# Routing the last batch in two halves, and making row targets inside their own expert block

### What does this kernel compute?

```python
    xf = x.reshape(-1, C)                       # 4096 tokens, C = 256
    logits = xf @ Wg                            # 8 experts
    top_w, top_i = jax.lax.top_k(logits, 2)
    top_w = jax.nn.softmax(top_w, axis=-1)
    one_hot = jax.nn.one_hot(top_i, 8, dtype=xf.dtype)
    combine = jnp.einsum('nk,nke->ne', top_w, one_hot)
    h = jnp.einsum('nc,ech->enh', xf, W1)       # hidden width 512
    g = jnp.einsum('nc,ech->enh', xf, W2)
    y = jnp.einsum('enh,ehc->enc', jax.nn.silu(h) * g, W3)
    out = jnp.einsum('enc,ne->nc', y, combine)
```

### What was edited?

The last batch is chosen, ranked and written in two parts, one for each of its groups (`ROUTES`, `ROUTE_AT`): group 6 in `middle(8)` and group 7 in `middle(9)`, eight indirect DMAs each. For that the logits of group 6 are made earlier: their transposes ahead of the last linear attention, their matmuls and the copy inside it. SyncE loads the weights of blocks 0 and 1 as soon as the table of blocks is there, and waits for the scatters only ahead of the first rows; in every block the rows are now loaded behind W3. ScalarE and VectorE split the weights of the first blocks ahead of the rows. The regions in the split buffer are placed anew. `row_targets(k)` is made in block k behind `hidden(k, 3)`, where it was made for block k+1 at the end of block k. In the diff `choose` and `find_places` are cut to the waits; elsewhere in them each operand of all eight tiles is sliced to `tiles`.

```diff
--- before.py
+++ after.py
@@ -78,6 +78,9 @@
     ROWS = TRASH + (NBK - TOP * B * S // BLK + 1) * BLK
     BLANKS = ROWS // P
     RW = E + 4
+    ROUTES = [(b, slice(0, T)) for b in range(B - 1)] + [(B - 1, slice(g * TG, (g + 1) * TG)) for g in range(G)]
+    ROUTE_AT = {2 * b + 3: b for b in range(B - 1)}
+    ROUTE_AT.update({NG + g: B - 1 + g for g in range(G)})
     RESULTS = (TOP + 1) * B * S + BLK
     assert ROWS % P == 0 and BLANKS <= B * H0 * S // P
 
@@ -250,14 +253,14 @@
         xrow = [at(24 + 2.125 * s, 2, RW) for s in range(2)]
         yrow = [at(28.5 + 2 * s, 2, E) for s in range(2)]
         silu = [at(36 + i, BLK) for i in range(2)]
-        W12_hi = [at(16 * s, 2 * C, HID, space=split) for s in range(2)]
-        W12_lo = [at(16 * s + 8, 2 * C, HID, space=split) for s in range(2)]
-        W3_hi = [at(32 + 8 * s, HC, E, space=split) for s in range(2)]
-        W3_lo = [at(36 + 8 * s, HC, E, space=split) for s in range(2)]
-        x_hi = [at(48 + 2 * s, C, BLK, space=split) for s in range(2)]
-        x_lo = [at(52 + 2 * s, C, BLK, space=split) for s in range(2)]
-        G_hi = [at(56 + i, BLK, space=split) for i in range(HC)]
-        G_lo = [at(60 + i, BLK, space=split) for i in range(HC)]
+        W12_hi = [at(48 * s, 2 * C, HID, space=split) for s in range(2)]
+        W12_lo = [at(48 * s + 8, 2 * C, HID, space=split) for s in range(2)]
+        W3_hi = [at(40 - 8 * s, HC, E, space=split) for s in range(2)]
+        W3_lo = [at(44 - 8 * s, HC, E, space=split) for s in range(2)]
+        x_hi = [at(16 + 2 * s, C, BLK, space=split) for s in range(2)]
+        x_lo = [at(20 + 2 * s, C, BLK, space=split) for s in range(2)]
+        G_hi = [at(24 + i, BLK, space=split) for i in range(HC)]
+        G_lo = [at(28 + i, BLK, space=split) for i in range(HC)]
 
         blocks_of = at(33, NX, NX)
         nblk = at(33.5, NX)
@@ -534,10 +537,13 @@
                     sp.wait_ge(s_w3_lo, k - 1)
                 sp.dma_start(W3s[s], W3[e].rearrange("(c p) n -> p c n", p=P)).then_inc(s_w3[s], 16)
 
+            def weigh_block(k, s, wait):
+                e = block_weights(k, s, wait)
+                block_out_weights(k, s, e, wait)
+
             def fetch_block(k, s, wait):
-                e = block_weights(k, s, wait)
+                weigh_block(k, s, wait)
                 block_rows(k, s, wait)
-                block_out_weights(k, s, e, wait)
 
             sp.wait_ge(s_modrow, 1)
             for l in range(2):
@@ -557,10 +563,12 @@
             sp.wait_ge(s_afree, 16 * (B + 1))
             for n in range(-1, NG + 1):
                 middle(n)
+            sp.wait_ge(s_table1, 1)
+            weigh_block(0, 0, False)
+            weigh_block(1, 1, False)
             sp.wait_ge(s_scat, B * TOP * T * 16)
-            sp.wait_ge(s_table1, 1)
-            fetch_block(0, 0, False)
-            fetch_block(1, 1, False)
+            block_rows(0, 0, False)
+            block_rows(1, 1, False)
             for b in range(B):
                 sp.dma_start(XF[b], res_dram[b]).then_inc(s_fin_in, 16)
             for b in range(B):
@@ -699,13 +707,14 @@
                         pool.wait_ge(s_p1sb, n * 2 * TG + 2 * j + 2)
                         nc.gpsimd.tensor_tensor(T1[:, j, :], T1[:, j, :], bqkvu_row[:, :], ALU.add).then_inc(s_t1, 1)
                     nc.gpsimd.drain()
-                if n >= 2 and n % 2 == 1:
-                    b = (n - 2) // G
-                    if b == 0:
+                if n in ROUTE_AT:
+                    e = ROUTE_AT[n]
+                    b, tiles = ROUTES[e]
+                    if e == 0:
                         pool.wait_ge(s_blank, 16 * BLANKS)
-                    pool.wait_ge(s_place, b + 1)
+                    pool.wait_ge(s_place, e + 1)
                     for k in range(TOP):
-                        for j in range(T):
+                        for j in range(T)[tiles]:
                             u = k * T + j
                             nc.gpsimd.indirect_dma_start(routed_dram[:, :],
                                                          bass.IndirectOffsetOnAxis(place[:, u:u + 1], 0),
@@ -993,7 +1002,7 @@
                 elif c == 0:
                     pe.wait_ge(s_spk, 2 * n + 2)
                     if n >= 2:
-                        pe.wait_ge(s_logit_sb, n - 1)
+                        pe.wait_ge(s_logit_sb, n - 1 if n < NG - 1 else n)
                         if n % 2 == 1:
                             pe.wait_ge(s_place, n // 2)
                 last = mm(bank[2 + c][:, :], kT[t % 3][:, c, :], qexps[t % 2][:, c, :, :].rearrange("p h n -> p (h n)"),
@@ -1025,6 +1034,8 @@
                 for j in range(TG + 1):
                     if j + 1 < TG:
                         linear_a(n, j + 1)
+                    if j == 0 and n == NG - 1:
+                        logit_sums(n - 1)
                     if j < TG:
                         linear_b(n, j, 0)
                     if j >= 1:
@@ -1036,38 +1047,57 @@
 
             def logits(n):
 
+                logit_rows(n)
+                logit_sums(n)
+
+            def logit_rows(n):
+
                 if n + 3 < NG:
                     pe.wait_ge(s_at[0], (n + 4) * TG)
+                elif n == NG - 2:
+                    pe.wait_ge(s_p1sb, NG * 2 * TG)
                 else:
                     pe.wait_ge(s_at[1], min(n + 2, NG) * TG)
                 for c in range(C):
                     transpose_norm(n, 3, H3[n % 4], c)
+
+            def logit_sums(n):
+
                 pe.wait_ge(s_hT[3], n * C + C)
                 pe.wait_ge(s_spk, 2 * min(n + 2, NG - 1) + 1)
+                if n == NG - 2:
+                    pe.wait_ge(s_logit_sb, n)
                 for j in range(TG):
                     for c in range(C):
                         last = mm(bank[2][:, j * NX:(j + 1) * NX], hT3[:, c, j * P:(j + 1) * P], Wg_sb[:, c, :],
                                   start=(c == 0), stop=(c == C - 1))
                 last.then_inc(s_logit, 1)
 
-            def ranks(b):
-
-                pe.wait_ge(s_onehot, b + 1)
+            def ranks(e):
+
+                b, tiles = ROUTES[e]
+                start, end = tiles.start, tiles.stop
+                pe.wait_ge(s_onehot, e + 1)
                 pe.wait_ge(s_spk, min(2 * (b * G + 4), 2 * NG))
-                mm(bank[3][:, 0:T * NX], before[:, :], chosen[:, :, :].rearrange("p t x -> p (t x)"),
+                if b == B - 1:
+                    pe.wait_ge(s_em, NG * TG * C)
+                    pe.wait_ge(s_place, e)
+                mm(bank[3][:, start * NX:end * NX], before[:, :], chosen[:, tiles, :].rearrange("p t x -> p (t x)"),
                    start=True, stop=False)
-                for j in range(T - 1):
-                    mm(bank[3][:, (j + 1) * NX:T * NX].rearrange("p (t x) -> p t x", x=NX), every[:, :],
-                       chosen[:, j:j + 1, :].to_broadcast([P, T - 1 - j, NX]), start=False, stop=(j == T - 2))
-                for j in range(T):
+                for j in range(start, end - 1):
+                    mm(bank[3][:, (j + 1) * NX:end * NX].rearrange("p (t x) -> p t x", x=NX), every[:, :],
+                       chosen[:, j:j + 1, :].to_broadcast([P, end - 1 - j, NX]), start=False, stop=(j == end - 2))
+                for j in range(start, end):
                     last = mm(bank[3][:, T * NX:(T + 1) * NX], every[:, :], chosen[:, j, :],
-                              start=(j == 0), stop=(j == T - 1))
+                              start=(j == start), stop=(j == end - 1))
                 last.then_inc(s_rank, 1)
 
             def middle(n):
 
                 if 0 <= n < NG:
                     ffn_in(n)
+                if n == NG:
+                    logit_rows(n - 2)
                 if 0 <= n - 1 < NG:
                     linear(n - 1)
                 if 0 <= n < NG:
@@ -1076,7 +1106,7 @@
                     linear_out(n - 1)
                 if n + 1 < NG:
                     heads_out(n + 1)
-                if 0 <= n - 2 < NG:
+                if 0 <= n - 2 < NG and n != NG:
                     logits(n - 2)
                 if 0 <= n < NG:
                     for c in range(C):
@@ -1087,8 +1117,8 @@
                         if n >= 0:
                             pe.wait_ge(s_p1sb, (n + 1) * 2 * TG - 1 + c)
                         transpose_norm(n + 1, 1, NB, c)
-                if n >= 2 and n % 2 == 1:
-                    ranks((n - 2) // G)
+                if n in ROUTE_AT:
+                    ranks(ROUTE_AT[n])
 
             def three(dst, w_hi, w_lo, x_hi, x_lo, start, stop):
 
@@ -1369,6 +1399,8 @@
                 for j in range(TG + 1):
                     if j + 1 < TG:
                         copy_qk(n, j + 1)
+                    if j == 0 and n == NG - 1:
+                        keep_logits(n - 1)
                     if j >= 1:
                         copy_o(n, j - 1)
                     if j == 1:
@@ -1381,6 +1413,10 @@
             def logits(n):
 
```

(130 more changed lines are left out.)

### What does the profiler show before the change?

One profiled execution on the slowest core, in us unless ns is written; L12 is line 12 of the kernel. 1 busy time (PEld: TensorE's weight loads), 2 busy tenths in 40 slices (PEclk: granted clock), 3 DMA queues, 4 the chain that ended last, 5 costly groups with the idle time before them and its releaser, 6 DMA issues.

```text
span 3159.5 us, 57112 instructions
## 1 busy us (share of the span) xinstructions
PE 2824.3 (89%) x20516; PEld 2195.0 (69%) x20516; DVE 2300.8 (73%) x4255; ACT 1995.8 (63%) x2637; POOL 1939.3 (61%) x1380
## 2 busy tenths in 40 slices
PE   7999999999998999999999986899888984699993
PEld 4777776777776777776777764655555663699893
DVE  3788887888887888886888874576777665466666
ACT  5788876788876888876888862444443332466661
POOL 3999992999983999965999950111311303577672
PEclk9999999999999999999999997999999996799996
DMA  4888996899896887775777773001110001766665
GB/s 138 188 197 199 195 198 150 192 199 196 198 199 146 196 160 160 156 156 108 157 160 157 158 154 107 7 14 40 47 41 7 28 7 51 243 210 213 208 207 194
DMA packets 1211377, 453.71 MB, mean 144 GB/s; under 512 B 1076784, under 2 KB 1184328, under 8 KB 1211152
## 3 DMA queue, kind: packets, MB, share of 16 engines
q1 hardware_dynamic: 1203344, 430.83, 57.6%
q0 software_dynamic: 7808, 19.86, 1.8%
HBM read 112.43 MB, written 69.71 MB: 58 GB/s over the span
## 4 chain that ended last, share of the span: by engine, by line
POOLq 37%; POOL 16%; issue 16%; PE 16%; DVE 6%; DMA 4%; ACT 3%; DVEq 1%; SPq 1%; ACTq 0%
POOLq L652 18%; POOLq L647 11%; POOL work L646 5%; POOLq L665 5%; POOL split L658 4%; PE pv_bank L942 4%; DMA expert_results_scratch<-work,to_row 3%; PE score_c L954 3%; POOL split L719 2%; PE pv_bank L999 2%; PE score_c L1016 2%; POOL expert_results_scratch L730 1%; POOL pool_tick L634 1%; POOLq L667 1%; ACT X L1317 1%
## 5 line engine op out<-in xcount | busy, mean ns | idle before, releaser
L846 PE MATMUL score_a<-split 128*128 128x512 f32 x2064 | 516.1, 399 | 20.2 <-POOL split L658 11.5
L846 PE MATMUL score_b<-split 128*128 128x512 f32 x2064 | 515.1, 398 | 12.5 <-POOL split L658 11.1
L846 PE MATMUL score_c<-split 128*128 128x512 f32 x2016 | 504.7, 399 | 21.3 <-POOL split L658 20.8
L646 POOL TENSOR_SCALAR work<-work,filt_h 128x1024 f32<-128x1024 f32 x180 | 512.9, 2850 | 10.2 <-issue 10.2
L846 PEld LDWEIGHTS score_a<-split 128*128 128x128 f32 x2064 | 374.3, 188 | 98.0 <-POOL split L658 13.6
L700 POOL TENSOR_TENSOR work<-work,bqkvu_row 128x1024 f32<-128x1024 f32 x32 | 77.6, 2424 | 585.6 <-ACT work L1193 585.6
L846 PEld LDWEIGHTS score_b<-split 128*128 128x128 f32 x2064 | 374.7, 188 | 88.1 <-POOL split L658 13.2
L846 PEld LDWEIGHTS score_c<-split 128*128 128x128 f32 x2016 | 367.0, 189 | 94.8 <-POOL split L658 22.9
L861 PEld LDWEIGHTS pv_bank<-V_head,arena 128*128 128x128 f16 x4096 | 227.1, 95 | 138.1 <-issue 134.9
L648 POOL TENSOR_TENSOR hT<-hT,work 128x1024 f32<-128x1024 f32 x128 | 306.7, 2396 | 14.1
L861 PE MATMUL pv_bank<-V_head,arena 128*128 128x49 bf16 x4096 | 281.6, 186 | 7.2 <-DMA arena<-work 7.2
(11 more groups left out here) (310 smaller groups left out, 6609.5 us busy)
## 6 DMA issues: line engine op xcount, KB each, us to landing
work<-in_L_ffn_W_dram SPq DMA_DIRECT2D x117, 512.0 KB, 4.5
routed_rows_scratch<-blank SPq DMA_DIRECT2D x288, 130.0 KB, 2.5
work<-routed_rows_scratch SPq DMA_DIRECT2D x39, 260.0 KB, 2.8
arena<-work SPq DMA_TRANSPOSE x512, 3.7
X<-in_L_attn_query_dram SPq DMA_DIRECT2D x8, 512.0 KB, 5.9
heads_scratch<-work SPq DMA_DIRECT2D x4, 1024.0 KB, 5.2
arena<-heads_scratch SPq DMA_DIRECT2D x8, 512.0 KB, 3.8
arena<-in_L_attn_query_dram SPq DMA_DIRECT2D x8, 512.0 KB, 7.5
```

Source lines behind the costliest of these rows:

```text
L646: nc.gpsimd.tensor_scalar(tap, K_raw[:, c, t:t + S], filt_h[i][:, c, t:t + 1], None, ALU.mult)
L846: last = mm(scores[lt % 3][:, ks], w[:, c, q], k[i][:, c, ks], start=(c == 0 and w is Q_hi and k is Kt_hi), stop=(c == C - 1 and w is Q_lo))
```

### How long did it take before?

| | |
|---|---|
| time, median of 3 (lowest to highest) | 3163.83 us (3161.72 to 3168.87) |
| profiled execution, time / span | 3161.26 us / 3159.5 us |
| granted TensorE clock, mean of the span | 0.959 |
| busy: PE, PEld, DVE, ACT, POOL | 89%, 69%, 73%, 63%, 61% |
| load of a block's routed rows (260 KB), median from issue to landing | 2.8 us |
| load of 512 KB of expert weights, median from issue to landing | 4.5 us |
| `keep_rows` (L1980) in the chain that ended last, eight blocks apart | at 2763.79 us and 2844.45 us |

### What was predicted before the run?

The prediction took the scatter-to-TensorE chain to bound the passage and the row-load cycle to bound the expert loop. Gains of 14 + 10, about 24 us, plus a little for a better loop, gave 3137 us, range 3115 to 3153.

### Did it help?

Change in run time: -0.55%.

| | before | changed |
|---|---|---|
| time, median (lowest to highest) | 3163.57 us (3161.72 to 3168.87) | 3145.84 us (3143.97 to 3149.45) |
| ratio, 95% interval | | 0.9945 [0.9933, 0.9958] |
| span of the profiled execution | 3159.5 us | 3142.1 us |
| granted TensorE clock, mean | 0.959 | 0.961 |

What follows compares the result with a forecast made beforehand.

Steps and rivals of the forecast that it cites:

- 14 us for the passage: From last attention group to first expert block: scatters and early weights save, early logits cost; net gain about 14 us.
- 10 us for the loop: Steady expert loop: 0.3 us a block saved over 36 blocks, counted as 10 us.
- another 3 us on top: Steady expert loop: a little more gain if it does better than its cycle; 3 us between 3140 and 3137 us.
- Eight scatters leave the chain, 10 us: Passage: eight of the last batch's 16 scatters go out during the last group's norm, saving 8 x 1.27 = 10 us.
- The early weights save 5 to 7 us: Passage: weights of blocks 0 and 1 load and are split during the other eight scatters, saving 5 to 7 us.
- The early logits cost 2 us: Last linear attention: 16 small logit matmuls (3.6 us) enter, partly in idle time; 2 us allowed.
- The wait of VectorE for the result scatter goes: Expert loop: VectorE's 37.7 us wait in 29 blocks, and TensorE's 20.3 us loss behind it, go; row load then waits for targets.
- a loop held by TensorE alone: Expert loop: matmuls and transposes need about 9.1 us a block; this would gain 33 us, which the prediction did not count.
- A cycle of about 9.8 us: Expert loop: third features 2.5 us, gating 2.1, weight split 1.2, targets 1.1, load 0.2 + 2.8, against 10.08 us a block.
- The strongest counter-case: Expert loop: VectorE's weight split against GpSimd's takes 1 us more; 10.8 us a block costs 26 us, about 3176 us; slower 0.06.

### Why the time came out as it did, and the prediction with it

**The main cause.** The changed kernel is 17.7 us faster (3145.84 against 3163.57 us), and the gain lies in the passage from the last linear attention to the first expert block: measured from a mark ahead of it (the exponential of the third batch's choice) it is 13.0 us shorter. The end of the expert loop gave 4.0 us, the 36 blocks before it took 2.9 us, and 3.3 us of the difference of the two profiled spans lay ahead of the mark, where both kernels do the same work but for one small copy a batch. With the last batch scattered whole, everything else as changed, the passage was 8.6 us longer (the kernel took 3151.26 us); with the first weights loaded late, everything else as changed, 3.6 us longer (3149.76 us). Four profiles with the changed passage agree within 1.6 us, so the first figure is clear of that spread and the second not by much.

**The prediction** was 3137 us, 3115 to 3153, faster. The time lies in the range and on the right side, 9 us above the likeliest case. It was 14 us for the passage and 10 us for the loop, about 24 us, which gives 3140 us, and another 3 us on top, for a loop that does better than its cycle, which none of its terms shows. From the mark on, 14.1 us were measured, made up otherwise: 13.0 us in the passage, a loss of 2.9 us in the loop, and 4.0 us at the end of the loop, which were not forecast. That the end made good for part of the loop is luck. Its steps:

- *Eight scatters leave the chain, 10 us.* Right: 8.6 us by the run with the last batch whole. The last scatter left 8.3 us earlier against the mark. It then landed in 6.1 us, with 3 MB of weights under way, where it had landed in 2.5 us, and part of the gain was given back there; with the first weights loaded late the same scatter landed in 2.7 us.
- *The early weights save 5 to 7 us.* 3.6 us where the last batch is already halved. Where it is not, about 6.8 us, an estimate: with the batch whole the passage was 4.4 us shorter than before, in spite of the 2.4 us of the next step. Each part is worth less beside the other, but the net of 14 us was close: 13.0 us.
- *The early logits cost 2 us.* From the mark to the last norm took 53.4 instead of 50.9 us: 2.4 us. Right. With the last batch whole and the logits early it was 53.7 us, so the delay comes with the logits.
- *The wait of VectorE for the result scatter goes, and the loop is then held by the row load,* which waits until the block's row targets are made from the rows before. Right. The wait fell from 37.7 to 1.5 us, and TensorE waited 24.0 us for the rows instead. Moving the targets ahead of the W3 split, and nothing else, took the block from 10.13 to 9.11 us and the kernel to 3109.57 us, with TensorE busy without a gap; one step earlier still gave no more (3111.27 us). The prediction put a loop held by TensorE alone at 33 us below the one before: with the targets ahead of the split it was 33.9 us (327.83 against 361.71 us).
- *A cycle of about 9.8 us, so 10 us gained in the loop.* This is the step that failed: the loop lost 2.9 us. The cycle is 10.17 us in the timeline, 10.13 in the mean of 36 blocks. Its parts as given sum to 9.9 and not 9.8, and the term from the transposes to the end of the third features (those of `hidden(k, 3)`) was put at 2.5 us where it is 2.85. TensorE's next matmul begins 2.65 us behind the transposes in the changed kernel, and the silu that waits for those features starts another 0.2 us later. The other terms were right within 0.15 us. So an error of 0.35 us in one term of six, and 0.1 us in the sum, turned a gain of 10 us into a loss of 2.9 us, since what was counted is a small difference of two cycles, 10.05 and 10.13 us, times 36.
- *The end of the loop* was not in the prediction. Before, the last row targets waited 7.4 us for a send of GpSimd, which itself stood 8.7 us; in the changed kernel that wait is 1.55 us. With the targets' move alone the end became 3.7 us shorter; with all of the change but that move, 0.3 us longer.
- *The strongest counter-case* (the split of W3 meets GpSimd's and takes 1 us more) did not come: the split took 1.24 us (median) and 1.28 us at most, where it took 1.22 us before. The cycle was longer than forecast all the same, for the reason above.

**What neither half would have told.** The targets' move alone is worth nothing (3163.26 us, ratio 1.0002). The passage alone, with the old place of the targets, makes the kernel slower (3170.58 us, ratio 1.0022), since a block then takes 10.53 us: VectorE waits 1.78 us a block for the result scatter instead of 1.28. Together they give 17.7 us. The longer wait is a longer landing of the block's second scatter (4.58 us before, 5.07 us here, to the start of the next targets). W3 is now asked for 0.5 us behind that scatter, where it was asked for 3.7 us ahead of it; that this is the reason is not shown, as the split buffers were moved as well.

**The scatter's landing.** A result scatter lands in 4.6 us (median) in the kernel before and in 2.4 us in the changed one, with the same bytes. Before, a block's first scatter was sent 0.8 us (mean) behind the start of the next W1 and W2 loads; after, it is sent about 5 us behind them, and the next ones leave about 5 us behind it (scatter at 2941.06, loads at 2946.55 us). With the targets' move alone, loads and addresses as before, it is 2.4 us too, so it is the moment of the scatter that counts there and not the order of the loads. By the Trainium skill, page "DMA: Bandwidth & Descriptors", section "Anatomy of one DMA — SWDGE (gpsimd) path", a DMA costs about 2.0 us fixed, mostly the receipt of the last byte, plus its bytes at 436 GB/s; an estimate from it for 128 KB is 2.3 us, and the 2.4 us of the changed kernel agree. The Trainium skill, same page, section "Latency and other measured facts", has the latency of HBM rise with load and the fixed cost fall with a lighter one; the 4.6 us beside weight transfers go the same way.

### What carries over to other kernels?

When a wait is taken away in a loop, write down the next cycle term by term, from the consumer's first instruction to the start of the instruction that waits, before counting a gain. If the new cycle is within a few tenths of the old one, the gain is unknown in sign, and the useful question is which step can leave the cycle: here the exchange of two calls on VectorE, which lets a 2.8 us load start 1.2 us earlier, was worth about 36 us (3109.57 against 3145.84 us), twice the whole change. Compare stages from a mark just ahead of the first changed code, as what lies ahead of it alone moved by up to 6 us between profiles.

### What did the runs show of the hardware that was not expected?

- GpSimd stood 8.73 us, with nothing that it waited for in the profile, between its last weight split and its next instruction, in the code that follows the loop. The figure is the same in all eight profiles; its reason stays open. It costs only where another engine waits for GpSimd just then: 7.4 us of VectorE's time before the change.
- The same indirect scatter of 128 rows lands in 4.6 us (median) when it is sent 0.8 us behind the start of 1 MB of weight loads, and in 2.4 us when it is sent about 5 us behind them.
- The last scatter of the passage took 6.1 us to land with 3 MB of weight loads under way, and 2.7 us when they were sent behind it.
